# The last expert's mask and gate moved into the next body's head, search and mixing laid behind the projections

## The edit

The mask, the two groups of transposes, their copies and the gate matmuls of expert 3 leave the drain. The next body does them for the batch that it mixes: the mask ahead of slot 0, the transposes in slot 3 into two banks that idle there (acc, pc[0]), the copies in slot 5, the matmuls in slot 7 into pc[1]; VectorE adds the result to the gate sum at the first mixing step. The mixing steps move from slots 0 to 7 to slots 8 to 13, the store of the mixed rows from slot 8 to slot 20. Search units are laid from slot 12 on instead of slot 0; their last slot stays.

```diff
-MIX_AT = [0, 0, 1, 1, 1, 2, 3, 4, 7]
+MIX_AT = [8, 8, 9, 9, 9, 10, 11, 12, 13]
-MIX_EXP, MIX_WEIGH, MIX_STORE = 1, 2, 8
+MIX_EXP, MIX_WEIGH, MIX_STORE = 9, 10, 20
+LATE = NE - 1
+LATE_TURN, LATE_COPY, LATE_GATE = 3, 5, 7
...
-    for e in range(NE):
+    for e in range(LATE):
         if slot == MASK_AT(e) + 3:
             jobs += [("gT", e, c) for c in range(2)]
...
-SEARCH = lay(search_units(), 0, SLOTS_ALL - 24)
+SEARCH = lay(search_units(), len(PROJECTIONS), SLOTS_ALL - 24)
...
+                    if mixing is not None:
+                        nc.gpsimd.tensor_tensor(expert(LATE), expert(LATE), pad[:, :].rearrange("p (t n d) -> p t n d", t=T, n=NH),
+                                                ALU.mult).then_inc(late_masked, 1)
+                        pool.wait_ge(late_masked, 1)
...
+                        if k == 0 and mixing is not None:
+                            pe.wait_ge(late_added, 1)
...
+                        if mixing is not None and slot == LATE_TURN:
+
+                            pe.wait_ge(late_masked, 1)
+                            for c, dst in enumerate((acc, pc[0])):
+                                transposes(dst, lambda t: outs[:, t, LATE, :, :].rearrange("p n d -> p (n d)"), half_tiles(c)).then_inc(late_turned, 1)
+                        if mixing is not None and slot == LATE_GATE:
+                            pe.wait_ge(late_copied, 2)
+                            for t in range(T):
+                                last = nc.tensor.matmul(pc[1][:, t * NH * NE:(t + 1) * NH * NE], gT[:, cols(t)], w_gate[:, LATE, :], start=True, stop=True)
+                            last.then_inc(late_gate, 1)
...
+                        if mixing is not None and slot == LATE_COPY:
+                            for c, src in enumerate((acc, pc[0])):
+                                act.wait_ge(late_turned, c + 1)
+                                nc.scalar.activation(gT[:, bank(c)], src[:, :], ACT.Copy).then_inc(late_copied, 1)
...
                         elif kind == "sxN":
+                            if mixing is not None and name[1] == 0:
+                                dve.wait_ge(late_gate, 1)
...
                         if m == 0:
+
+                            dve.wait_ge(late_gate, 1)
+                            g2 = gl[:, :, :, :].rearrange("p t n e -> p t (n e)")
+                            nc.vector.tensor_tensor(g2, pc[1][:, 0:T * NH * NE].rearrange("p (t m) -> p t m", t=T), g2,
+                                                    ALU.add).then_inc(late_added, 1)
+                            dve.wait_ge(late_added, 1)
```

More of the change, by code:

```diff
@@ L509, in build @@
         masked = sem("masked")
+        late_masked = sem("late_masked")
+        late_turned = sem("late_turned")
+        late_copied = sem("late_copied")
+        late_gate = sem("late_gate")
+        late_added = sem("late_added")
         mix_v = sem("mix_v")
@@ L827, in _ @@
                             nc.gpsimd.tensor_tensor(expert(2), expert(2), expert(3), ALU.add).then_inc(mix_p, 1)
-                        for e in range(NE) if maps is not None else []:
+                        for e in range(LATE) if maps is not None else []:
                             if slot == MASK_AT(e):
```

## What the kernel has to compute

```python
x = x + gnn(adj, layernorm(x))          # first 25 neighbours of each row, gathered, maximum over them  ("search")
x = x + expert_ffn(layernorm(x))        # one of 32 experts for each row                                 ("first")
x = x + relation_attention(layernorm(x), adj)                                                          # ("first")
x = x + mixture(layernorm(x))           # below                                                          ("maps", "mixing")

sx = x @ hl_w + hl_b; pad = sx == 0                      # 4 heads of 32
q, k, v = sx @ wq, sx @ wk, sx @ wv                      # q for 4 experts of each head
qkv = softmax(causal(q @ k.T * d**0.5)) @ v              # 16 maps of 1024 x 1024 a batch
qkv = where(pad, 0, qkv)                                 # the mask
gs = softmax(concat_experts(qkv) @ gate_w + gate_b)      # the gate, a sum over the four experts
mixed = sum_over_experts(qkv * gs)                       # the mixing; layernorm and two small layers follow
```

## The kernel as it stood

| what | value |
|---|---|
| median of three runs | 3999.62 us (3984.62 to 4007.04) |
| profiled execution, its span | 3989.55 us, 3987.9 us |
| TensorE / VectorE / ScalarE / GpSimd busy, share of the span | 73% / 63% / 38% / 25% |

### Its profile

The page is one execution under the profiler, slowest core; times in us unless marked ns, Lnnn a source line. Parts: engine busy times, 40 slices in busy tenths (PEclk is TensorE's granted clock), DMA queues, the critical chain, the costliest instruction groups (busy, mean ns, idle before and its releaser), DMA issues. The chain is left out here.

```text
span 3987.9 us, 46980 instructions
## 1 busy us (share of the span) xinstructions
PE 2905.5 (73%) x14469; PEld 1744.2 (44%) x14488; DVE 2499.9 (63%) x7269; ACT 1506.0 (38%) x2960; POOL 1008.7 (25%) x868
## 2 busy tenths in 40 slices
PE   0055588877887688868887788768887898798334
PEld 0033435454455345544554445434554455454223
DVE  6546657756675747765775667574775365554688
ACT  0413234542454235523453245423452355255111
POOL 5434231213212411223111322240221000100455
PEclk9977789988998688979998889869897999799556
DMA  5544333224321513133222333150412020200220
GB/s 117 85 64 91 86 48 71 51 45 86 67 54 18 107 21 96 26 88 49 69 49 63 69 67 56 29 103 12 98 27 59 16 69 12 64 17 16 53 63 21
DMA packets 176536, 229.51 MB, mean 58 GB/s; under 512 B 41084, under 2 KB 132778, under 8 KB 176234
## 3 DMA queue, kind: packets, MB, share of 16 engines
q1 hardware_dynamic: 140256, 173.10, 15.7%
q0 software_dynamic: 23168, 47.49, 12.5%
q10 hardware_dynamic: 12810, 5.38, 0.5%
HBM read 137.76 MB, written 25.17 MB: 41 GB/s over the span
## 5 line engine op out<-in xcount | busy, mean ns | idle before, releaser
L1156 ACT ACTIVATE probs<-pc 128x512 f32<-128x512 f32 (+3 forms) x1536 | 736.3, 492 | 1237.9 <-PE acc L1022 621.6
L799 POOL DMA_INDIRECT feats<-table,idx x684 | 675.4, 987 | 1667.7 <-DVE agg L1463 1200.7
L1520 DVE CUSTOM_DVE_ANT_0 ring_m<-ring_m,mask_max 128x128 f32<-128x128 f32 (+3 forms) x1024 | 498.7, 498 | 555.2 <-PE ring_m L966 541.3
L1006 PE MATMUL pc<-qs,ks 128*128 128x512 f32 (+3 forms) x1536 | 685.5, 454 | 108.9 <-ACT qs L1133 80.8
L966 PE MATMUL ring_m<-ks,qs 96*128 96x512 f32 (+3 forms) x1536 | 630.1, 443 | 140.4 <-issue 62.1
L1022 PE MATMUL acc<-probs,values 128*64 128x512 f32 (+3 forms) x3072 | 623.8, 530 | 0.0
L1524 DVE TENSOR_REDUCE mrow<-ring_m 128x1 f32<-128x512 f32 x512 | 351.0, 686 | 258.2 <-PE ring_m L966 244.4
L1006 PEld LDWEIGHTS pc<-qs,ks 128*128 128x128 f32 x1536 | 304.9, 199 | 355.9 <-ACT probs L1156 173.1
L966 PEld LDWEIGHTS ring_m<-ks,qs 96*128 96x128 f32 x1536 | 329.3, 221 | 225.0 <-DVE mrow L1520 91.5
L832 POOL TENSOR_TENSOR outs<-outs,pad 128x1024 f32<-128x1024 f32 x32 | 68.1, 2129 | 998.4 <-DVE outs L1555 998.2
L1022 PEld LDWEIGHTS acc<-probs,values 128*64 128x64 f32 x3072 | 197.7, 144 | 275.4 <-issue 229.4
(11 more groups left out here) (282 smaller groups left out, 4543.5 us busy)
## 6 DMA issues: line engine op xcount, KB each, us to landing
adj<-in_adj SPq DMA_DIRECT2D x128, 512.0 KB, 4.8
qs<-parts_h SPq DMA_DIRECT2D x192, 128.0 KB
qs<-probs SPq DMA_DIRECT2D x96, 128.0 KB
qs<-parts_l SPq DMA_DIRECT2D x96, 128.0 KB
feats<-table,idx POOLq DMA_INDIRECT x684, 5.2
x_d<-x SPq DMA_DIRECT2D x16, 512.0 KB, 3.9
ks<-parts_h SPq DMA_DIRECT2D x64, 128.0 KB, 2.5
x<-in_x SPq DMA_DIRECT2D x9, 512.0 KB, 5.0
```

The source lines that it names most:

```text
L799: nc.gpsimd.indirect_dma_start((feats_odd if odd else feats)[h][:, slot - h * HALF[0], :], None, table[0:TROWS, :] if opening else table[: ...
L1006: last = nc.tensor.matmul(pc[k % 2][:, 0:w], ks[:, n, cols(j)], qs[p // 2 % 2][:, n, s0:s0 + w], start=True, stop=not own)
L1156: nc.scalar.activation(probs[k % PROBS][:, 0:w], pc[k % 2][:, 0:w], ACT.Exp, scale=SCALE).then_inc(pr_ready, 1)
L1520: nc.vector.tensor_tensor_reduce(out=src[:, 0:w], in0=src[:, 0:w], in1=mask_max[:, HALF_N - w:], scale=1.0, scalar=-3.4e38, op0=ALU.add, o ...
```

## Timing with the edit

Run time went up by 0.98%.

With the change the kernel takes 4035.51 us (4030.85 to 4037.12, four runs) against 3995.08 us before on the same chip: 1.0098 times as long, with a 95% interval of 1.0067 to 1.013. It is slower, by about 1%. The profiled execution took 4034.95 us and has a span of 4033.3 us, 45.4 us more than before. TensorE, VectorE and ScalarE are busy for less time than before; only GpSimd shows more, by 17 us.

What follows compares the result with a forecast made beforehand. Pairs were taken as bound by TensorE and its in-order feeding queues, body seams by chains in which TensorE mostly waits. 41 + 36 - 18 = 59 us off 3999.6 gave 3940 us, range 3890 to 3985.

Steps and rivals of the forecast that it cites:

- tails: End of a batch body, after its last output piece: without expert 3's mask and chain, 5.9 us less in seven bodies, 41 us.
- heads: Body start, first transpose to first maxima matmul: search and mixing behind the projections save 9 us each, six heads, 36 us.
- crowding of the search: Search of six bodies must fit into some 25 us less: about 3 us lost each, 18 us.
- The way to a slower kernel that the prediction named: Maxima and pairs: late mixing and crowded search delay them about 13 us a body over seam savings; about 4030 us.
- the 59 us of savings: Whole kernel: net forecast saving, tails 41 plus heads 36 minus search crowding 18, off 3999.6 us.
- VectorE's busy share of 63%: Search of six bodies: VectorE's busy share, stated beside the estimated loss of about 3 us each.

## Looking back

### Why the prediction was wrong

The kernel became slower, 4035.51 us against 3995.08. The main cause: the change took VectorE's search and mixing out of a stretch where VectorE would wait anyway, the projections and the stacking transfers, and put them right before and between the first row maxima, where VectorE sets the pace. The search is the larger part: laid late it makes the stretch from VectorE's first maximum to the first scores matmul about 8.5 us longer in a body (29.7 to 38.2 us in the kernel before, 31.0 to 39.4 with the rest of the change). With the search laid from slot 0 again and everything else of the change kept, the kernel took 3975.86 us, where the whole change took 4035.51; the kernel before with the search moved alone took 4092.64 us, against 3991.51 for the kernel before on the same chip.

In the profiled executions the terms come out so, forecast against measured: tails -41 and -45.1 us, heads -36 and +11.8, crowding of the search +18 and +64.3, a late first body 0 and +19.1; with -4.7 at the end that is +45.4 us where -59 was forecast.

- **The tail was right.** The prediction had 5.9 us in each of seven bodies, 41 us, with the layernorm as the chain that ends last once the mask is gone. Measured: the time from the last output copy to the next body fell from 14.0 to 7.5 us, 45.1 us over the seven. The layernorm step that took 2.12 us beside the mask took 0.17 without it. The Trainium skill, "SBUF — State Buffer", section "SBUF: two separate sides", says that VectorE and GpSimd share a port pair, and that a GpSimd instruction or a VectorE instruction with two inputs in SBUF holds it to its end while the other is blocked; the two equal durations of 2.12 us agree.

- **The head was the first step that failed.** The prediction said that behind the projections neither search nor mixing is in the way, and counted 36 us off in six heads. TensorE's half of it came true: its first maxima matmul came at 32.4 us of a body instead of 40.0. But the prediction took that as the end of the head. The maxima are read by VectorE, and VectorE had the mixing right before them and then, in one body read from the trace, waited 4.62 us for adjacency rows. SyncE issues their loads behind 24 stacking transfers and a store, and the store waited for a copy that VectorE made only during the mixing. VectorE's first maximum came at 41.7 us instead of 40.4, and the heads together got 11.8 us longer over seven bodies. With the two loads issued ahead of all that it came at 37.4, and the kernel took 4003.86 us. With the mixing moved alone, in the kernel before, it came at 45.6, and the kernel took 4034.96 us against 3988.58.

- **The crowding of the search was mis-sized and put in the wrong place.** The prediction spread it over the body at 3 us each, 18 us. Nearly all of it lies in one place: from VectorE's first maximum to the first scores matmul 39.4 us instead of 29.7, 58.2 us over seven bodies. VectorE's order there is fixed: a search unit of the first tile, then a maximum, then the next unit. In the same body TensorE waited some 15 us for VectorE's maxima in that stretch, against 3.7 us before. The pairs behind it grew by 6.1 us in all. With the change but the search at slot 0 the stretch took 31.0 us; with the search late in the kernel before, 38.2. About 7 of the 58.2 us are the mixing's, which moved alone made the seven stretches 6.7 us longer. How much of the search's loss is its own work and how much its waits, no run separates.

- **One term was missing.** The prediction counted nothing for the body ahead of the first one with maps, which has no projections for the search to lie behind. Its search simply starts behind units of the first layers: VectorE stood idle for 13.85 us waiting for TensorE, and the next body began 19.1 us later. With the search back at slot 0 in that body alone it began at 446.45 us, as before; the time of that kernel, 4027.23 us, is too uncertain to show 19 us.

- **The way to a slower kernel that the prediction named** was just this, mixing behind the late gate and the crowded search delaying the maxima by about 13 us a body, with about 4030 us. That sum holds only if the 59 us of savings are taken off the seven bodies' 91; the measured delay was 10.9 us a body (76.1 over seven) against tails that gave back 45.1. Slower was given a chance of 5%; the prediction set VectorE's busy share of 63% against the crowding, as if it were room. A share says nothing on where in the body the room is: before, VectorE worked 27.15 of 38 us in the head, which looked like a nuisance and was work done almost for free (with the search alone moved out of it, VectorE came to its first maximum only 1.0 us earlier), while in the stretch of the maxima behind it it was busy for 26.67 of 29.8 us.

The Trainium skill, "PSUM — Partial Sum Buffer", section "Engine vs sequencer instructions", says that VectorE's queue is strictly first in, first out. The trace agrees: the maxima lay ready in three banks of TensorE's ring while VectorE waited 4.62 us for a load that they do not need.

Left open: the pairs' time differed by up to 38 us between profiled executions of these kernels. It goes with the granted clock: over six bodies in each of seven executions, the pairs of one body took from 336.4 us at a mean granted clock of 0.96 to 360.8 us at 0.88, with a correlation of -0.94 between the two. What moved the clock, and so what part of the medians it makes, is not shown.

### What to carry to other kernels

Before work is moved off a chain, look at which engine's in-order queue it lands in and what stands behind it there. Here filler work cost least where its own engine waits, even though another engine then looked delayed. When a stage is handed from one engine to another, its end is the moment when the reader takes it, so a head that one engine finishes 7.6 us earlier is worth nothing if the reader comes later. A unit that needs a transfer should not be placed ahead of a bottleneck without its transfer being issued well before it, and the queue that issues it should be read for waits on the very engine that needs it.

### What the runs showed of the hardware that was not expected

Two moves on the same engine did not add up. In the kernel before, the search moved alone cost 101 us and the mixing moved alone 46 us; both together, with tails that give back 45 us, cost 40 us, not 102. In the profiled executions 46 us are missing from the sum. Of these 34.5 lie in the pairs, where the clock differed, so only about 11 us belong to the seams and the maxima.

TensorE's matmuls in the pairs of one body (1560 in the trace) were busy for 316.05 us at a mean granted clock of 0.88 and for 296.68 us at 0.94, in two bodies of one execution (the kernel before with the search moved alone). A VectorE step of 8 values a partition was stretched from 0.17 to 2.12 us, the whole of a GpSimd instruction that it overlapped, and with the mixing moved two search steps of 0.21 and 0.15 us grew to 1.84 and 1.71 us beside GpSimd's mixing.
